# Scores of a graph attention layer: computed in node order and transposed to rows, instead of computed as rows

### Which function is being tuned?

```python
h = jnp.einsum('bnd,ade->bane', feat_in, W)
th = jnp.tanh(h)
attn_src = jnp.einsum('bane,aeo->bano', th, w_src)     # s
attn_dst = jnp.einsum('bane,aeo->bano', th, w_dst)     # d
attn = attn_src + jnp.swapaxes(attn_dst, 2, 3)
attn = jnp.where(attn >= 0, attn, LEAKY_ALPHA * attn)
attn = jnp.where(mask, jnp.float32(-999.0), attn)
attn = jax.nn.softmax(attn, axis=-1)
feat_out = jnp.einsum('banm,bame->bane', attn, h) + b
feat_out = jax.nn.elu(feat_out)
gate = jax.nn.sigmoid(feat_in @ H_w.T + H_b)
return gate * feat_out + (1.0 - gate) * feat_in
x = _layernorm(x + layer(x, adj, ...), axis=-1)
```

### Which lines change?

In the three graph attention layers the scores are computed the other way round: the transposed tanh `thT` is the stationary side and the 24 score columns are the moving one, for each half of the nodes. ScalarE copies the result, `sd_ps`, into a new SBUF tile of 128 columns a half (24 used, the others zero); TensorE transposes that into the rows `sdT_ps`. `relative_scores` adds only the maxima to `sd_ps`, which stays in PSUM; its two f16 products with `pick_sd16` go. In a step the transposes stand behind the first third of the gate product's first half; in the step from layer 1 to 2 they stand behind the whole gate product. The new tile is cleared once on GpSimd at the start (not shown).

```diff
 
                 def scores(g):
                     pe.wait_ge(tht_sb_ready.sem, tht_sb_ready.at(g))
-                    for k in range(KC):
-                        last = nc.tensor.matmul(sdT_ps, score_mat[:, g.layer % 2, k, :], thT[:, k, :],
-                                                start=(k == 0), stop=(k == KC - 1))
+                    for t in range(NT):
+                        for k in range(KC):
+                            last = nc.tensor.matmul(sd_ps[:, t, :], thT[:, k, t * P:(t + 1) * P],
+                                                    score_mat[:, g.layer % 2, k, 0:2 * HEADS],
+                                                    start=(t == 0 and k == 0), stop=(k == KC - 1), skip_group_check=True)
+                    last.then_inc(sdn_ready.sem, 1)
+
+                def transpose_sd(g):
+                    pe.wait_ge(sd_kept.sem, sd_kept.at(g))
+                    for t in range(NT):
+                        last = nc.tensor.transpose(sdT_ps[:, t * P:(t + 1) * P], sd_sb[:, t, :], ident[:, :])
                     last.then_inc(sdt_ready.sem, 1)
 
                 def relative_scores(g):
 
                     pe.wait_ge(max_mat_ready.sem, max_mat_ready.at(g))
                     pe.wait_ge(parts_ready.sem, parts_ready.at(g))
-                    nc.tensor.matmul(t_flat[:, 0:NT * 2 * HEADS], ones[:, :],
-                                     max_mat[:, :, :].rearrange("p t c -> p (t c)"), start=True, stop=False,
-                                     skip_group_check=True)
-                    for t in range(NT):
-                        last = nc.tensor.matmul(sd_ps[:, t, :], s_parts[:, g.p, t * P:(t + 1) * P], pick_sd16[:, :],
-                                                start=False, stop=True, skip_group_check=True)
+                    last = nc.tensor.matmul(t_flat[:, 0:NT * 2 * HEADS], ones[:, :],
+                                            max_mat[:, :, :].rearrange("p t c -> p (t c)"), start=False, stop=True,
+                                            skip_group_check=True)
                     last.then_inc(sd_ready.sem, 1)
 
                 def gate_part(g, t, k):
...
                     if exists(n):
                         scores(n)
                         gate_part(n, 0, 0)
+                        transpose_sd(n)
                     sum_head(g, 1)
                     if exists(n):
                         gate_part(n, 0, 1)
...
                     pe.wait_ge(pick_ready, 2)
                     bias_values(g)
                     scores(g)
+                    transpose_sd(g)
                     gate(g)
                     relative_scores(g)
                     pe.wait_ge(gd_ready.sem, gd_ready.at(g))
...
                     transpose_probs(g, 5)
                     scores(n)
                     gate(n)
+                    transpose_sd(n)
                     attend(g, 4)
                     attend(g, 5)
                     relative_scores(n)
...
                     row = gate_bias[:, GATS.index(g.layer), :].rearrange("p (o c) -> p o c", o=1).to_broadcast([P, NT, C])
                     nc.scalar.activation(ps_h[:, :, 0:C], row, ACT.Copy, scale=WSCALE).then_inc(gate_seeded.sem, 1)
 
+                def keep_sd(g):
+                    act.wait_ge(sdn_ready.sem, sdn_ready.at(g))
+                    nc.scalar.activation(sd_sb[:, :, 0:2 * HEADS], sd_ps, ACT.Copy).then_inc(sd_kept.sem, 1)
+
                 def keep_sd_hi(g):
                     act.wait_ge(sdt_ready.sem, sdt_ready.at(g))
                     nc.scalar.activation(s_parts[0:2 * HEADS, g.p, :], sdT_ps[0:2 * HEADS, :], ACT.Copy)\
...
                         keep_thT(n)
                         seed_gate(n)
                         load_mask(n)
+                        keep_sd(n)
                         keep_sd_hi(n)
                         negate_adj(n)
                     if is_gat(b):
...
                         keep_thT(g)
                         keep_h(g)
                         seed_gate(g)
+                        keep_sd(g)
                         keep_sd_hi(g)
                         negate_adj(g)
                         exp_gd(g)
...
                     seed_gate(n)
                     exp_scores(g, 4)
                     exp_scores(g, 5)
+                    keep_sd(n)
                     keep_sd_hi(n)
                     keep_probsT_hi(g, 4)
                     keep_probsT_hi(g, 5)
```

More of the change, by code:

```diff
@@ L170, in residual_graph_layers @@
         eps_half = sb("eps_half", [P, NT])
+        sd_sb = sb("sd_sb", [P, NT, P])
         sd_max = sb("sd_max", [2 * HEADS, 1])
@@ L349, in residual_graph_layers @@
         tht_sb_ready = Signal(sem("tht_sb_ready"), B, GATS)
+        sdn_ready = Signal(sem("sdn_ready"), B, GATS)
+        sd_kept = Signal(sem("sd_kept"), B, GATS)
         sdt_ready = Signal(sem("sdt_ready"), B, GATS)
@@ L1678, in _ @@
                 nc.gpsimd.memset(max_mat[:, :, :], 0.0)
+                nc.gpsimd.memset(sd_sb[:, :, :], 0.0)
                 nc.gpsimd.memset(minus_half[:, :], -0.5)
```

### What did one profiled run look like?

How to read it: one execution, slowest core, us unless ns; L and a number is a source line. 1 busy time by engine, 2 the same in 40 slices (tenths; PEclk the granted TensorE clock), 3 DMA queues, 4 the chain that set the end, 5 groups by cost and what they waited for, 6 DMA issues and landing times. The chain is left out here.

```text
span 2389.6 us, 72533 instructions
## 1 busy us (share of the span) xinstructions
PE 2271.5 (95%) x26314; PEld 1789.3 (75%) x26314; DVE 2066.2 (86%) x4622; ACT 1525.9 (64%) x2700; POOL 1495.2 (63%) x1361
## 2 busy tenths in 40 slices
PE   7899999996999999999997989999999999999995
PEld 4677777775777777777774777777777777877774
DVE  5999999997777777777785899999999999999997
ACT  4566666664666666666664666666666666666664
POOL 2677777775534444444442567777778777777776
PEclk9999999998999999999998999999999999999998
DMA  2322222222211112111120222222222222222221
GB/s 76 98 78 71 84 76 72 81 70 72 65 61 53 55 62 63 55 57 55 63 63 29 86 65 84 72 76 78 70 83 78 73 85 77 71 84 72 76 78 54
DMA packets 150721, 168.33 MB, mean 70 GB/s; under 512 B 45670, under 2 KB 150640, under 8 KB 150640
## 3 DMA queue, kind: packets, MB, share of 16 engines
q1 hardware_dynamic: 115824, 158.84, 20.8%
q10 hardware_dynamic: 34816, 8.40, 1.6%
HBM read 115.69 MB, written 50.33 MB: 69 GB/s over the span
## 5 line engine op out<-in xcount | busy, mean ns | idle before, releaser
L1398 DVE SCALAR_TENSOR_TENSOR buf_a<-ps_b,mask 128x512 f16<-128x512 f32 x1152 | 765.8, 678 | 74.8 <-PE ps_b L735 70.2
L735 PE MATMUL ps_b<-s_parts,pick 128*128 128x256 f16 x2304 | 440.5, 273 | 20.9 <-DVE buf_a L1398 20.6
L759 PEld LDWEIGHTS ps_o<-buf_b,buf_a 128*128 128x128 f16 x9216 | 413.0, 97 | 54.0 <-DVE buf_a L1398 1.8
L759 PE MATMUL ps_o<-buf_b,buf_a 128*128 128x66 f16 x9216 | 450.5, 193 | 1.4 <-DVE buf_a L1398 1.3
L735 PEld LDWEIGHTS ps_b<-s_parts,pick 128*128 128x128 f16 x2304 | 208.7, 98 | 120.4 <-DVE buf_a L1398 18.9
L266 PE MATMUL ps_h<-w_hi,x_hi 128*128 128x384 f16 x762 | 252.0, 331 | 14.4 <-DVE x_lo L1371 10.5
L1230 ACT ACTIVATE probs<-masked,neg_max 128x256 f32<-128x256 f32 x384 | 170.1, 500 | 139.1 <-DVE neg_max L1504 136.9
L267 PE MATMUL ps_h<-w_lo,x_hi 128*128 128x384 f16 x762 | 251.7, 330 | 0.0
L268 PE MATMUL ps_h<-w_hi,x_lo 128*128 128x384 f16 x762 | 251.7, 330 | 0.0
L1701 POOL TENSOR_TENSOR buf_d<-buf_d,buf_c 128x768 f32<-128x768 f32 x96 | 242.6, 2527 | 0.6
L1092 ACT ACTIVATE th<-ps_h 128x768 f32<-128x768 f32 x96 | 77.9, 811 | 213.0 <-PE ps_h L268 213.0
(11 more groups left out here) (142 smaller groups left out, 6116.6 us busy)
## 6 DMA issues: line engine op xcount, KB each, us to landing
x_kept<-x_out SPq DMA_DIRECT2D x96, 384.0 KB, 2.6
x_in<-x_kept SPq DMA_DIRECT2D x96, 384.0 KB, 3.3
x_res<-x_kept SPq DMA_DIRECT2D x96, 384.0 KB, 3.1
x_in<-in_x SPq DMA_DIRECT2D x32, 384.0 KB, 3.3
x_res<-in_x SPq DMA_DIRECT2D x32, 384.0 KB, 3.2
out_x<-x_out SPq DMA_DIRECT2D x32, 384.0 KB, 2.5
mask<-in_adjT ACTq DMA_DIRECT2D x96, 64.0 KB, 1.9
pick<-s_parts SPq DMA_DIRECT2D x192, 6.0 KB
```

The costliest lines, as they stand in the source:

```text
L735: last = nc.tensor.matmul(ps_b[:, h % 2, m * N:(m + 1) * N], pick[:, g.p, h, m * P:(m + 1) * P], s_parts[:, g.p, :], start=True, stop=True)
L759: last = nc.tensor.matmul(sums[:, t, h % HALF].rearrange("p r e -> p (r e)"), w_att[:, h % NW, m, t * P:(t + 1) * P], vals[g.p][:, r, m, h ...
L1398: nc.vector.scalar_tensor_tensor(w_att[:, h % NW], ps_b[:, h % 2, :].rearrange("p (m n) -> p m n", m=NT), 0.0, mask[:, g.p], op0=ALU.is_lt ...
```

### What were the times without the change?

| | before |
|---|---|
| time, median of 3 (lowest, highest) | 2391.22 us (2389.3, 2392.62) |
| the profiled execution: its time | 2391.39 us |
| the profiled execution: span of the core | 2389.6 us |
| TensorE matmuls (PE) busy | 2271.5 us, 95% |
| TensorE weight loads (PEld, beside the matmuls) busy | 1789.3 us, 75% |
| VectorE (DVE) busy | 2066.2 us, 86% |
| ScalarE (ACT) busy | 1525.9 us, 64% |
| GpSimd (POOL) busy | 1495.2 us, 63% |
| mean granted clock of TensorE, share of full speed | 0.984 |

### Did it help?

Run time went up by 2.3%.

The changed kernel takes 2445.98 us (median; 2444.32 to 2446.71) against 2391.46 us for the kernel before, run beside it: a ratio of 1.0228, 95% interval 1.0216 to 1.0240. It is 54.5 us slower, 0.57 us for each of the 96 graphs of the changed layers. The profiled execution took 2446.71 us, its span is 2444.9 us, and the mean granted clock was 0.983, where before it was 0.984.

A forecast was written before the change was run, and what follows sets the result against it. The prediction took TensorE to set the pace in the changed layers; the greater of 0.28 us added work and 0.6 us late maxima, partly absorbed, gave 0.5 us a graph, +48 us: 2439 us, range 2408 to 2460 us.

The forecast's parts named there:

- TensorE sets the pace: In the three changed layers TensorE idles 0.26 us a graph, so a microsecond gained or lost there counts nearly whole, 96 times.
- Twelve short passes cost as much as six long ones: Score product on TensorE: twelve f32 passes of 24 columns take about 1.5 us, against 1.38 us for six of 256.
- Two transposes 0.22 us: On TensorE, the two added f32 transposes cost 0.11 us each, 0.22 us a graph.
- the two f16 products that fall away 0.06 us: On TensorE, dropping the two f16 products gives back an estimated 0.06 us a graph.
- the 0.28 us of the forecast: TensorE's own added work a graph: new passes and transposes less the dropped f16 products, +27 us over all graphs.
- The maximum comes 0.6 us later: VectorE's maximum waits behind ScalarE's copy, a third of the gate product and the transposes; TensorE takes the maxima without slack.
- with part of it absorbed: Of the greater delay, 0.6 us at TensorE's product of the maxima, 0.5 us a graph was taken, +48 us.
- the larger of the two delays: At TensorE's product of the maxima, the delay is the greater of 0.28 us added work and 0.6 us late maximum.
- The way to a faster kernel: Twelve score passes on TensorE at 0.06 us each take 0.7 us, saving 0.5 us net: 2345 us; chance of faster 0.08.

### Why was the prediction right?

The prediction was 2439 us in a range of 2408 to 2460 us; measured were 2445.98 us, 54.5 us slower, where 48 us were forecast.

**The main cause.** The new scores reach VectorE's maximum later, since they pass over a copy on ScalarE, a piece of the gate product and two transposes. VectorE works in program order and stands still ahead of the maximum; everything behind it comes late, and TensorE, which has hardly any idle time in these layers, waits for the maxima. Putting VectorE's maximum one place later in its order, with TensorE's new work all in place, took the kernel from 2446.0 to 2404.2 us: 42 of the 54.5 us hang on that wait (0.47 us a graph, of which 0.37 us came with the change and 0.10 us was there before). The same move in the kernel before changed nothing that counts (2393.9 beside 2392.3 us). The other way round, a useless copy of 0.53 us put on ScalarE ahead of the rounding in the kernel before cost 37.5 us, with TensorE's instructions unchanged.

**TensorE sets the pace, so each of its microseconds counts 96 times.** Right. The pieces on TensorE add up to 0.528 us a graph, the step grew by 0.533 us (16.435 to 16.968 us), and 0.528 times 96 is 51 us. The rest lies outside the usual steps. By the starts of the score products over the whole trace, the first steps of layers 0 and 2 are 2.2 and 3.2 us longer and the stretch across layer 1 is 2.4 us longer, while the first scores come 2.0 us sooner. The kernel before with only the maximum moved, which took as long as before, differs from it at these places by up to 2.4 us too, so these amounts can't be put down to the change.

**Twelve short passes cost as much as six long ones, since the f32 weight loads set the pace.** That short passes buy nothing was right; the size was off. The forecast took 0.125 us a pass from a product with 48 columns, 1.5 us in all, 0.12 us more than before. Measured were 1.341 us, 0.112 us a pass, which is 0.035 us less than the 1.376 us of the old form. The moving side shrank from 256 columns to 24, the passes doubled, and the time stayed. The transposes, with one f32 load each and 128 moving columns, took 0.124 us each, so from 24 to 128 columns the columns hardly count. That it is the load that sets this floor fits the loads that are listed beside the passes, busy for 1.42 us where the product is listed for 1.50 us, but no run changed the load alone.

The Trainium skill, TensorE: Matmul & The Clock Gate, section LDWEIGHTS (loading the stationary operand), puts a weight load at its columns divided by 1.2 in nanoseconds, whatever the rows; for 128 columns that is 107 ns, an estimate by that page. The trace agrees with it for these f32 loads, at 0.112 us a pass, and not for the f16 loads of this kernel, of which one with its product of 24 columns takes 0.027 us.

**Two transposes 0.22 us, the two f16 products that fall away 0.06 us.** Measured 0.248 us and 0.055 us. TensorE's added work is so 0.16 us a graph (0.248 less 0.035 less 0.055), not the 0.28 us of the forecast. That is the term that was over-sized, by 0.12 us: the passes by 0.155 us, against which the transposes were taken 0.03 us too short.

**The maximum comes 0.6 us later, and TensorE has no slack there.** Counted from the start of the score product the maximum began 2.12 us later before and 2.68 us after, a delay of 0.56 us, and the product of the maxima 0.55 us later (one step; 0.58 us in the mean). The forecast then took 0.5 us for the whole, "with part of it absorbed". That deduction came from no row, and nothing was absorbed: of the 0.58 us only the 0.055 us of the two products that fall away came back, and the whole was 0.533 us. The forecast held because it took the larger of the two delays and did not add them: TensorE's own additional 0.21 us ahead of that place (0.248 less 0.035) passed while the maxima were on their way, and only the other 0.37 us shows as waiting. The over-sized work on TensorE did no harm to the number, since the smaller of the two delays did not enter it. That this error fell where it did not count is luck.

**Why the two parts don't simply add.** With the maximum moved in the changed kernel, and the wait gone, the usual step is 16.50 us against 16.45 us before: 0.05 us more, less than the 0.16 us of added work. There was a wait of about 0.10 us for the maxima already (0.34 us from the sums ahead of it to that product, where the sums alone take 0.24 us), and with VectorE no longer idle it closed: the distance is 0.24 us now. A further 0.02 us went from the product of the maxima itself (0.258 to 0.235 us).

So 5 of the 12 us that this kernel stays above the one before are the usual steps. The rest is outside them. In its profiled execution, whose span is 18 us longer than before, two steps behind the start of layers 0 and 2 took 21.5 and 19.1 us at a granted clock of 0.81 and 0.86, where the same two took 16.8 and 16.3 us at 0.97 and 1.00 before. These 7.5 us go with the lower clock and not with more work. That execution took 2409.5 us; the three that took 2404 us were not profiled. The first steps of layers 0 and 2 are 1.6 and 3.1 us longer than before, much as in the changed kernel.

**The way to a faster kernel, given a chance of 0.08,** needed passes of 0.06 us. They took 0.112 us. Even so the twelve passes freed 0.035 us a graph, and the transposes ate seven times that.

### What carries over to other kernels?

When a result is taken apart into more hops, look at the in-order engine that takes it, not at the one that does the hops: what stands behind the waiting instruction on that engine pays for the whole delay, although it needs nothing of it. If a neighbour in its order is ready, exchange the two; here one exchange of two instructions gave back 42 of 54.5 us. And making the moving side of a f32 product smaller, at the price of more passes, can gain nothing: twelve passes of 24 columns took 1.34 us, six of 256 columns 1.38 us.

### What did the runs show of the hardware that was not expected?

- A f32 pass with 128x128 weights costs 0.112 us for 24 moving columns and 0.23 us for 256. Two f16 products with 24 columns, each with its own load, took 0.053 us from start to start, 0.027 us each: a f16 load with its product is four times as quick as a f32 pass of as many columns.

The Trainium skill, TensorE: Matmul & The Clock Gate, section Weight-path perf modes — Fast Weight Load (FWL) and DoubleRow, says that the fast weight load is on for loads of 128 columns that are not f32. The trace agrees: 0.112 us for a f32 pass, 0.027 us for a f16 load with its product, at 24 columns in both.

- The list of waits understates a wait of TensorE behind short matmuls: 0.30 us are listed where the distance of the starts, 0.71 us against 0.24 us elsewhere, gives 0.47 us, because the modelled passage of the last matmul (0.193 us for one) covers the rest. Before the change the list showed nothing there, and yet 0.10 us was waiting.
- With the score product moved behind the first third of the gate product, its same six passes were 0.08 us shorter than in their old place (1.296 against 1.376 us, to the start of what follows). What stands ahead of it and behind it differs; whether that explains it was not tried.
- Near the start of a layer there is a step of 26 us in which TensorE is busy for only 18 us. The step behind it was granted 0.97 of the clock in the kernel before and 0.81 in the changed kernel with the maximum moved, and took 16.8 and 21.5 us. Why it was less there is open.
